# A scan layer and a product-key expert layer: half-tile weights in banks of their own, an earlier load, and other forms of four small operations

**Trace summary.** How to read it: one execution, slowest core, us unless ns; L and a number is a source line. 1 busy time by engine, 2 the same in 40 slices (tenths; PEclk the granted TensorE clock), 3 DMA queues, 4 the chain that set the end, 5 groups by cost and what they waited for, 6 DMA issues and landing times.

```text
span 3398.4 us, 105635 instructions
## 1 busy us (share of the span) xinstructions
PE 2977.8 (88%) x39299; PEld 2114.1 (62%) x39299; DVE 3066.4 (90%) x8653; ACT 1615.6 (48%) x2421; POOL 2208.6 (65%) x2608
## 2 busy tenths in 40 slices
PE   5888887888888756599999999999999999999999
PEld 2333343333433345378778777877878787787777
DVE  5999999999999845799999999999999999999995
ACT  3233433334333122355565556566556655655654
POOL 4888888888888800456566556656655665665664
PEclk8899999999999866699999999999999999999999
DMA  4332223232223120000000000000000000000000
GB/s 150 87 99 90 87 86 96 90 99 89 83 90 93 65 95 12 9 18 18 21 19 20 18 21 18 18 21 21 16 20 21 18 18 21 21 17 19 21 15 15
DMA packets 118571, 157.77 MB, mean 46 GB/s; under 512 B 15168, under 2 KB 82656, under 8 KB 117568
## 3 DMA queue, kind: packets, MB, share of 16 engines
q1 hardware_dynamic: 118208, 152.10, 14.6%
HBM read 105.92 MB, written 33.55 MB: 41 GB/s over the span
## 4 chain that ended last, share of the span: by engine, by line
PE 26%; DVE 20%; issue 6%; DVEq 4%; DMA 4%; SPq 0%; POOL 0%; POOLq 0%; ACT 0%
PE ps_a L1656 4%; PE ps_h L1646 4%; DMA exs<-x2t_dram 4%; PE ps_h L1648 3%; PE ps_h L1647 3%; DVE s L1730 3%; PE ps_s L1625 3%; DVE i L1741 3%; PE ps_o L1688 3%; PE ps_o L1690 3%; PE ps_o L1689 3%; DVE stage L1809 2%; DVE uh L1796 2%; DVE cand L66 2%; DVEq L1800 2%
## 5 line engine op out<-in xcount | busy, mean ns | idle before, releaser
L1493 POOL TENSOR_TENSOR gp<-stage,gp 128x512 f16<-128x512 f32 x512 | 596.4, 1170 | 695.5 <-DVE vl L1802 337.3
L398 POOL TENSOR_TENSOR prod<-state,q_s 128x512 f32<-128x512 f32 x512 | 657.5, 1290 | 128.1 <-DVE state L704 121.1
L1646 PE MATMUL ps_h<-ext,down_t 128*128 128x128 f16 x4096 | 726.6, 222 | 0.4 <-ACT stage L1555 0.4
L1648 PE MATMUL ps_h<-ext,down_t 128*128 128x128 f16 x4096 | 724.9, 221 | 0.0
L1647 PE MATMUL ps_h<-ext,down_t 128*128 128x128 f16 x4096 | 724.7, 221 | 0.0
L868 PE MATMUL o_ps<-prod,red 128*128 128x512 f32 x1024 | 571.2, 643 | 118.4 <-DVE og L633 115.3
L1564 ACT ACTIVATE gp<-stage 128x512 f16<-128x512 f32 x512 | 322.2, 629 | 662.8 <-DVE stage L1809 662.5
L1688 PE MATMUL ps_o<-up_s,gp 128*128 128x256 f16 x2048 | 559.0, 273 | 19.1 <-POOL gp L1493 19.0
L1690 PE MATMUL ps_o<-up_s,gp 128*128 128x256 f16 x2048 | 558.9, 273 | 0.0
L1689 PE MATMUL ps_o<-up_s,gp 128*128 128x256 f16 x2048 | 558.9, 273 | 0.0
L704 DVE TENSOR_TENSOR_SCAN state<-fb,carry,kv 128x512 f32<-128x512 f32 x320 | 402.8, 1269 | 44.7 <-ACT fb L491 36.9
(11 more groups left out here) (226 smaller groups left out, 5805.7 us busy)
## 6 DMA issues: line engine op xcount, KB each, us to landing
v_d<-v_dram SPq DMA_DIRECT2D x192, 256.0 KB
v_s<-v_p SPq DMA_DIRECT2D x192, 64.0 KB, 2.0
x_in<-in_L_attn_x SPq DMA_DIRECT2D x16, 512.0 KB, 3.9
v_dram<-v_f SPq DMA_DIRECT2D x16, 512.0 KB, 3.1
x_res<-in_L_attn_x SPq DMA_DIRECT2D x16, 512.0 KB, 5.8
x2t_dram<-x2t SPq DMA_DIRECT2D x16, 512.0 KB, 3.0
x_dram<-x SPq DMA_DIRECT2D x16, 512.0 KB, 4.3
exs<-x2t_dram SPq DMA_DIRECT2D x64, 128.0 KB, 3.3
```

The costliest lines, as they stand in the source:

```text
L398: nc.gpsimd.tensor_tensor(prod[:, u % NPROD, :], state[:, u % NS, :], q_s[b][:, u // D, :], ALU.mult).then_inc(s_prod, 1)
L1493: nc.gpsimd.tensor_tensor(gp[i][:, 1, :, ts], gh[i][:, j], gp[i][:, 0, :, ts], ALU.subtract).then_inc(s_gl, 1)
L1646: nc.tensor.matmul(out_k, down_t[:, 0, c, l, :], xt[i][:, 0, c, :], start=c == 0, stop=False)
L1648: last = nc.tensor.matmul(out_k, down_t[:, 1, c, l, :], xt[i][:, 0, c, :], start=False, stop=c == EG - 1)
```

**Timings so far.**

| What (page, whole span) | value |
|---|---|
| the profiled execution, its own time / its span | 3400.24 us / 3398.4 us |
| busy share PE / DVE / ACT / POOL | 88% / 90% / 48% / 65% |
| L704 DVE scans, 320 + others | 1269 ns each |
| L398 POOL prod, 512 | 1290 ns each, 657.5 us |
| L1796 DVE high_hot, 256 | 1431 ns each, 366.4 us |
| L1493 POOL low, 512 | 1170 ns each, 596.4 us |
| L1656 PE weights, 16384 matmuls | 290.8 us busy |
| chain that ended last, by engine | PE 26%, DVE 20%, issue 6%, DVEq 4%, DMA 4% |

**Reference program.**

```python
def attn(x):                              # x is (2, 4096, 256), 16 heads of 16
    q, k = silu(x @ Wq), silu(x @ Wk); v = x @ Wv
    f = sigmoid(x @ Wf1 @ Wf2); g = sigmoid(x @ Wg1 @ Wg2)
    S = f[..., :, None] * S + k[..., :, None] * v[..., None, :]   # per token, in order
    o = einsum('bhk,bhkv->bhv', q * 16 ** -0.5, S)
    og = (o * g) * rsqrt(mean((o * g) ** 2, per head) + 1e-5)
    return (og * norm_weight) @ Wo
def ffn(x):                               # 8 heads, 64 x 64 experts, top 8 of 8 x 8 pairs
    q = batchnorm(x @ w_q)
    sim = einsum('pbnhd,hkpd->pbnhk', q, keys)
    scores, indices = top8 of (top8(sim[0])[:, None] + top8(sim[1])[None, :])
    h = gelu_tanh(einsum('bnd,bnhkd->bnhk', x, down_embed[indices]))
    return einsum('bnhk,bnhkd->bnd', softmax(scores) * h, up_embed[indices])
x = x + attn(layernorm(x)); out = x + ffn(layernorm(x))
```

**Modification.** In the expert stage weights works by quarters (32 tokens, 64 matmuls at once) and not by groups: group A (tokens 0 to 15 of 32) comes from the upper half of the array and group B from the lower, each in a bank of its own, with a semaphore for each. The order of tokens in the folded table changes with it. On the sync engine the load for the similarities is issued ahead of the load for the hidden values. In the attention stage the carry is saved by a reduction over one element and not by a copy, the epsilon of both layer norms is added on POOL and not on DVE, and the reciprocal root of the head norm is written to PSUM, from where DVE reads it.

```diff
...
         mhalf = sb("mhalf", [P, SUB])
+        eps4 = sb("eps4", [P, SUB])
         x_in = sb("x_in", [P, SUB, E])
...
         def _(pool):
...
             nc.gpsimd.memset(mhalf[:], -0.5)
+            nc.gpsimd.memset(eps4[:], LN_EPS)
             nc.gpsimd.memset(eps[:], LN_EPS)
...
             def head_rstd(n):
...
                 pool.wait_ge(s_var, n + 1)
+                nc.gpsimd.tensor_tensor(veps[:], mv[:, :, 1], eps4[:], ALU.add)
+                pool.drain()
                 nc.gpsimd.tensor_tensor(rstd[:], veps[:], mhalf[:], ALU.pow)
...
             def tail_rstd(n):
                 pool.wait_ge(s_var2, n + 1)
+                nc.gpsimd.tensor_tensor(veps2[:], mv2[:, :, 1], eps4[:], ALU.add)
+                pool.drain()
                 nc.gpsimd.tensor_tensor(rstd2[:], veps2[:], mhalf[:], ALU.pow)
...
                 act.wait_ge(s_lns, n + 1)
-                nc.scalar.activation(sq[:], sq[:], ACT.Exp, scale=-0.5).then_inc(s_rms, 1)
+                nc.scalar.activation(pm[:].rearrange("p c t -> p (c t)"), sq[:], ACT.Exp, scale=-0.5).then_inc(s_rms, 1)
 
             def tail_x2t(n):
...
             def head_var(n):
...
                 for s in range(SUB):
-                    nc.vector.bn_aggr(mv[:, s, :], st[:, s, :])
-                dve.drain()
-                nc.vector.tensor_scalar(veps[:], mv[:, :, 1], LN_EPS, None, ALU.add).then_inc(s_var, 1)
+                    i = nc.vector.bn_aggr(mv[:, s, :], st[:, s, :])
+                i.then_inc(s_var, 1)
 
             def head_low(n, b, c):
...
                 ts = slice(g * TILE, (g + 1) * TILE)
-                nc.vector.tensor_tensor(og[:, ts], og[:, ts], sq[:, ts], ALU.mult).then_inc(s_ogn, 1)
+                nc.vector.tensor_tensor(og[:, ts], pm[:, g, :], og[:, ts], ALU.mult).then_inc(s_ogn, 1)
 
             def tail_x1(n, half):
...
             def tail_var(n):
...
                 for s in range(SUB):
-                    nc.vector.bn_aggr(mv2[:, s, :], st2[:, s, :])
-                dve.drain()
-                nc.vector.tensor_scalar(veps2[:], mv2[:, :, 1], LN_EPS, None, ALU.add).then_inc(s_var2, 1)
+                    i = nc.vector.bn_aggr(mv2[:, s, :], st2[:, s, :])
+                i.then_inc(s_var2, 1)
 
             def tail_low(n, c):
...
             def save_carry(n, b, j):
...
                 u = 4 * j
-                nc.vector.tensor_copy(carry[b][:, u:u + 4], state[:, u % NS:u % NS + 4, TILE - 1]).then_inc(s_carry, 1)
+                nc.vector.tensor_reduce(carry[b][:, u:u + 4], state[:, u % NS:u % NS + 4, TILE - 1:TILE], AX.X,
+                                        ALU.max).then_inc(s_carry, 1)
 
             def heavy(n, b, tail, head, cov, stats):
...
         ps_h = [ps(f"ps_h{i}", [P, 4, P]) for i in range(2)]
-        ps_a = [ps(f"ps_a{i}", [P, 2, 8, ELO]) for i in range(4)]
+        ps_a = [ps(f"ps_a{i}", [P, CP, ELO]) for i in range(4)]
         ps_o = ps("ps_o", [P, 512])
...
         s_simh = sem("e_simh")
-        s_half = sem("e_half")
         s_ss = sem("e_ss")
...
         s_oc = sem("e_oc")
-        s_a = sem("e_a")
+        s_a = [sem(f"e_a{i}") for i in range(2)]
         s_g = sem("e_g")
...
             def period(m, it, i, first, left):
+                if left > 4:
+                    load_xs(m + 4, i)
                 if left > 2:
                     load_xt(m + 2, i)
-                if left > 4:
-                    load_xs(m + 4, i)
                 load_x1(m, i)
...
 
-            def gate_row(j, n, b, part):
-
-                c, p = j // 2, j % 2 * 8 + n
-                rows = slice(b * FH * TOPK, (b + 1) * FH * TOPK)
-                return nc.tensor.matmul(ps_a[j % 4][:, b, n, :], uh[c][rows, p, :], vl[c][rows, part, p, :], start=part == 0,
-                                        stop=part == 1)
-
-            def weights(m, j):
-
-                if j % 2 == 0:
-                    pe.wait_ge(s_oc, NQ * m + j // 2 + 1)
-                reach(pe, s_g, m * AG + j - 3)
-                before = j > 0 or not (isinstance(m, int) and m == 0)
-                reach(pe, s_half, m * AG + j)
-                for n in range(8):
+            def weights(m, c):
+
+                pe.wait_ge(s_oc, NQ * m + c + 1)
+                reach(pe, s_g, m * AG + 2 * c - 2)
+                for p in range(CP):
                     for part in range(2):
-                        first_half = gate_row(j, n, 0, part)
-                        if before:
-                            last = gate_row((j - 1) % AG, n, 1, part)
-                first_half.then_inc(s_half, 1)
-                if before:
-                    last.then_inc(s_a, 1)
-
-            def weights_end():
-                pe.wait_ge(s_half, SUBTILES * AG)
-                for n in range(8):
-                    for part in range(2):
-                        last = gate_row(AG - 1, n, 1, part)
-                last.then_inc(s_a, 1)
+                        for b in range(2):
+                            rows = slice(b * FH * TOPK, (b + 1) * FH * TOPK)
+                            last = nc.tensor.matmul(ps_a[c % 2 * 2 + b][:, p, :], uh[c][rows, p, :], vl[c][rows, part, p, :],
+                                                    start=part == 0, stop=part == 1)
+                            if p == CP - 1 and part == 1:
+                                last.then_inc(s_a[b], 1)
 
             def combine(m, i, j):
...
                 for j in range(AG):
-                    weights(m, j)
+                    if j % 2 == 0:
+                        weights(m, j // 2)
                     if left > 1 and j == 3:
...
             passes(pe, period)
-            weights_end()
             combine(SUBTILES - 2, 0, AG - 1)
...
             def high_hot(m, c):
                 dve.wait_ge(s_rtt, NQ * m + c + 1)
-                reach(dve, s_a, (m - 1) * AG + 2 * c + 2)
+                for b in range(2):
+                    reach(dve, s_a[b], NQ * (m - 1) + c + 1)
                 nc.vector.tensor_tensor(split(uh[c][:]), whole(iota), along(c, 0, EHI), ALU.is_equal).then_inc(s_uh, 1)
...
             def low_hot(m, c):
...
             def gate(m, i, j):
 
-                dve.wait_ge(s_a, m * AG + j + 1)
+                dve.wait_ge(s_a[j % 2], NQ * m + j // 2 + 1)
                 if j == 0:
                     dve.wait_ge(s_gh, m * AG + AG)
-                nc.vector.scalar_tensor_tensor(gh[i][:, j], ps_a[j % 4][:].rearrange("p b n l -> p l (b n)"), scl[:, 8:9],
+                nc.vector.scalar_tensor_tensor(gh[i][:, j], ps_a[j % 4][:].rearrange("p n l -> p l n"), scl[:, 8:9],
                                                gh[i][:, j], ALU.mult, ALU.mult).then_inc(s_g, 1)
...
             def finish(m, it, i):
...
     bm = np.arange(P)[:, None] // D == np.arange(P)[None, :] // D
-    tok, second = np.arange(P), np.arange(P) % 16 // 8
+    tok, second = np.arange(P), np.arange(P) % 32 // 16
     route = np.zeros((P, ROUTE))
...
     route[:, EHI:EHI + ELO] = np.arange(ELO)
-    route[:, EHI + ELO:EHI + ELO + PAIRS] = (tok // 16 * 8 + tok % 8)[:, None] == np.arange(PAIRS)
+    route[:, EHI + ELO:EHI + ELO + PAIRS] = (tok // 32 * 16 + tok % 16)[:, None] == np.arange(PAIRS)
     route[:, ROUTE - CAND - 2] = second == 0
...
```

**Effect.** New time over old: 0.9756, so faster.

The changed kernel takes 3322.55 us (median of 4 runs, 3321.83 to 3323.03) against 3405.01 us of the kernel before beside it: ratio 0.9756, 95% interval 0.9727 to 0.9785. It is 82.5 us faster. The profiled execution took 3321.83 us, its span 3319.8 us, so 78.6 us less span than the one before.

A forecast was written before the change was run, and what follows sets the result against it. The prediction took DVE as busiest in attention, with POOL the next limit, and DVE as setting the experts' end. Savings of 72 us in attention and about 25 us in the experts, together about 97 us, gave 3302 us, range 3255 to 3350 us.

The forecast's parts named there:

- 72 in the attention stage: Attention stage: 6.2 us a tile freed on DVE, counted as 4.5 us a tile, 72 us in all.
- 25 in the experts: Expert stage: DVE sets the end, so about 25 us of TensorE's gain reaches it.
- DVE would set the end: Expert stage: DVE, busy 1733 of 1800 us with drains beside, sets the end, not TensorE.
- the 22.2 us of waits seen in 1800 us: Expert stage: DVE's wait on the weights, 22.2 us, the only wait of its own that the change removes.
- TensorE would lose most of its wait on the one-hot rows: Expert stage: TensorE loses most of its 16.7 us wait on the one-hot rows.
- The norm's factor in PSUM changes nothing that shows.: Attention stage: writing the head norm's factor to PSUM was given no visible effect.
- The two additions of epsilon: Attention stage: two additions leave DVE for POOL, some 0.9 us each, saving 1.8 us a tile.
- The carry: Attention stage: 8 copies a tile become short reductions, each saving 0.55 us, 4.4 us a tile.
- a deduction for GpSimd: Attention stage: 6.2 us a tile cut to 4.5 us, for POOL's limit and the forget gate's wait.
- GpSimd as the next limit: Attention tile: POOL takes on two small additions and becomes the next limit; its 8.6 us idle is not all usable.
- The rival that was named: POOL's low products shift onto 256 one-hot comparisons, 0.58 us each: near 3478 us; unlikely, chance of slower 0.03.

**Why the prediction was right in sum and wrong in three of its terms.**

The forecast was 97 us less (72 in the attention stage, 25 in the experts); the profiled executions show 46 and 32 us, the medians 82.5 us together.

The main cause, in the attention stage: small operations of VectorE (DVE) no longer wait for GpSimd (POOL), nor GpSimd for them. The copy of four elements a partition took 690 ns on average and 0.14 us in a gap of GpSimd; 112 of the 128 copies ended within 0.04 us of the end of a GpSimd instruction. With the copy alone replaced by a reduction (132 ns) the kernel took 3369.0 us against 3404.9 us, and the stage 1097.7 against 1128.3 us. With the norm's factor put back into SBUF the changed kernel took 3342.8 us in place of 3322.6 us, and the stage 1102.4 against 1081.9 us. So 31 us come from the carry and some 20 us from the factor in PSUM, and epsilon takes some 5 us back, which is within what the stage differs between executions.

The main cause, in the expert stage: DVE, busy 1733 of 1800 us, no longer waits for late weights. Its waits on them went from 47.9 us in the stage to 7.2 us, and the stage from 1975.0 to 1942.6 us from gate to gate. With the load order alone it took 1950.6 us, with the weights by quarters alone 1944.1 us, and in both a subtile of 128 tokens took 30.84 us, as in the changed kernel, against 31.28 us before. That DVE would set the end was right: after the change the chain that ended last is DVE for 44% of the span and PE (TensorE) for 2%. The 25 us came out as 32: the forecast took only the 22.2 us of waits seen in 1800 us, and left out 25.7 us outside that stretch. That TensorE would lose most of its wait on the one-hot rows was wrong: it grew from 16.7 to 42.3 us in 1800 us, which cost nothing that shows, as DVE sets the end.

What failed:

- "The norm's factor in PSUM changes nothing that shows." It is worth 20 us, and the forecast gave no reason for its zero. In the kernel before, the product by this factor took 661 ns of DVE and showed no wait; the wait was in GpSimd's rows, where the 30 products that ran beside it took 1.63 us and the others 1.27 us. Once the carry was quicker, the product itself waited too (1021 ns on average with the copy alone replaced). A wait between two engines is to be looked for on both of them.
- The two additions of epsilon were to save 1.8 us a tile. Moved alone, they save nothing (ratio 1.001, interval 0.999 to 1.003): DVE was busy 28 us less with them and waited 34 us longer for TensorE.
- The carry was to save 4.4 us a tile, 70 us, before a deduction for GpSimd. DVE's copies did become 68 us shorter, but 31 us reached the end. With the copy alone replaced DVE's wait for the values that TensorE spreads grew from 21.4 to 44.6 us, and the product by the norm's factor became some 11 us longer.

The forecast put the loss down to GpSimd as the next limit. It is not, in the changed kernel: with its work cut from 62 to 55.5 us a tile the tile stays at 68.2 us. What sets the 68.2 us stays open. TensorE's waits in one tile (total us, times, longest) were before

```profile
PE o_ps L868 <- DVE og L633: 7.2, 1, 7.2
PE pp L795 <- ACT xn L437: 3.5, 1, 3.5
PE vb L860 <- DVE kv L689: 0.5, 1, 0.5
```

and after

```profile
PE o_ps L873 <- DVE og L638: 6.5, 2, 6.3
PE pp L800 <- ACT xn L443: 2.0, 1, 2.0
```

These waits became 2.7 us shorter, and the tile 3.5 us. But the longest of them is a wait for DVE, which itself waits for TensorE in the same tile, and no engine is full: in 68.3 us TensorE is busy 59.8 us, DVE 60.8 us and GpSimd 62.2 us. That TensorE comes out of its long wait at a granted clock of 0.51 is not the limit either: with 20 matmuls put into that wait the clock was 1.00 and the stretch behind it took 3.5 us in place of 6.1 us, but the kernel took 3323.9 us against 3322.6 us. No run took other work off TensorE.

That the sum came so near is in part luck. The terms that the forecast had in the attention stage, the carry and epsilon, gave 26 us of its 72 us (1128.3 against 1102.4 us with the factor in SBUF). The 20 us of the factor, which it had at zero, and the expert stage's 7 us more made up for part of this. With the factor back in SBUF the kernel took 3342.8 us, 41 us from the forecast and 7 us inside its range.

In these traces the carry took 690 ns as a copy and 132 ns as a reduction, and the product 1019 ns with both operands in SBUF and 664 ns with one in PSUM. The 30 products of GpSimd that took 1.63 us beside it stood in the trace of the kernel before, so there was a reason to price the product, as the copy was, and not to put it at zero.

The rival that was named, GpSimd's low products moving onto the one-hot comparisons, did not occur: these took 1431 ns before and 1406 ns after. A comparison does take longer beside GpSimd: before, the 67 of 256 that began with an instruction of GpSimd under way took 2042 ns on average, and the other 189 took 1215 ns. After the change it was again 67, at 1960 ns.

**What to carry to other kernels.**

Where GpSimd is busy most of the time, price DVE's small copies and its two-operand products by what they take in a gap of GpSimd and beside it, and look at GpSimd's rows for the other half of the wait. When several engines are near full and wait for one another, time freed on one reaches the end only in part: here 68 us of DVE's copies gave 31 us. List the waits of every engine in one tile before and after, and test a suspected limit by taking work off that engine alone, as the shortened products of GpSimd did here; busy time and waits of an engine add up to the tile on every engine and do not show which one sets it. Two edits that remove the same wait do not add up, so measure each alone before keeping both.

**What the runs showed of the hardware that was not expected.**

TensorE came out of an idle stretch of 6.3 us (DVE's gate) at a granted clock of 0.51 over the next 6.1 us; from 641 to 646 us it was 0.50, and from 646.6 us, with TensorE at work, 1.00 again. With 20 matmuls of 512 columns put into that stretch the clock behind it was 1.00, and the work behind it took 3.5 us up to the values that DVE waited for. The kernel was no faster for it (3323.9 us against 3322.6 us without).

In the products that DVE and GpSimd held up, the one that began later took longer, by a little less than what was left of the other. With the factor in SBUF, a product of DVE that began 0.87 us before a GpSimd product ended took 1.43 us in place of 0.66 us. A GpSimd product that began when DVE's product had 0.50 us left took 1.63 us in place of 1.27 us.
